# Attention kernel: one PSUM-to-SBUF copy per batch goes from VectorE to ScalarE

## The edit

The copy of the fourth transposed bank (`t3`, k of heads 8 to 15, 128 x 1024 fp16) leaves VectorE's list, where it stood behind `add_x`, and enters ScalarE's, behind exponential 2 and ahead of `squares(..., 1)` and exponential 3. It has a semaphore of its own, `tr3_sb`, for which scores 4 wait and the ring's next user of that bank.

```diff
+        tr3_sb = sem("tr3_sb")
...
-        READER |= {f"q{k}": (qkv_sb, 4, k + 1) for k in range(4)} | {f"t{k}": (tr_sb, 4, k + 1) for k in range(4)}
+        READER |= {f"q{k}": (qkv_sb, 4, k + 1) for k in range(4)} | {f"t{k}": (tr_sb, 3, k + 1) for k in range(3)} | {"t3": (tr3_sb, 1, 1)}
...
+            def copy_last(m):
+                if m is None:
+                    return
+                act.wait_ge(tr_mm, at(m, 4, 4))
+                wait(act, s_mm, at(m, 8, 0))
+                nc.scalar.activation(kT[:, 4:8].rearrange("p a t -> p (a t)"), rb["t3"][:].bitcast(F16), ACT.Copy).then_inc(tr3_sb, 1)
+
...
                 exponential(batch(-1), 2)
+                copy_last(batch(-1))
                 squares(batch(1), 1)
...
-                copy_turned(batch(0), 3)
                 head_sums(batch(1), 0)
...
                 if hp % 4 == 0:
-                    pe.wait_ge(tr_sb, at(m, 4, 2 + hp // 2))
+                    pe.wait_ge(tr_sb, at(m, 3, 2 + hp // 4))
+                if hp == 4:
+                    pe.wait_ge(tr3_sb, at(m, 1, 1))
...
                 if fixed(centre, B - 1):
-                    pe.wait_ge(tr_sb, at((None, B - 1), 4, 2))
+                    pe.wait_ge(tr_sb, at((None, B - 1), 3, 2))
                     head()
```

## What the kernel has to compute

```python
h = modulate(rmsnorm(x, g1, D), scale_msa, shift_msa)
qkv = h @ qkv_w.T + qkv_b
qkv = qkv.reshape(B, N, 3, HEADS, HEAD_DIM).transpose(2, 0, 3, 1, 4)
q, k, v = (qkv[0], qkv[1], qkv[2])
q = rmsnorm(q, qg, HEAD_DIM)
k = rmsnorm(k, kg, HEAD_DIM)
q = q * HEAD_DIM ** (-0.5)
attn = jax.nn.softmax(jnp.einsum('bhqd,bhkd->bhqk', q, k), axis=-1)
o = jnp.einsum('bhqk,bhkd->bhqd', attn, v)
```

## The kernel as it stood

| what | value |
|---|---|
| measured, median of 3 (lowest to highest) | 1321.22 us (1319.32 to 1334.16) |
| profiled execution: its own time / its span | 1321.63 us / 1319.9 us |
| granted TensorE clock, mean share of full speed | 0.987 |
| TensorE busy | 1244.9 us (94%) |
| VectorE busy | 1028.9 us (78%) |
| ScalarE busy | 886.5 us (67%) |
| chain that ended last | PE 81%, DVE 8%, issue 3%, ACT 2% |

### One profiled run, no edit

The page is one execution under the profiler, slowest core; times in us unless marked ns, Lnnn a source line. Parts: engine busy times, 40 slices in busy tenths (PEclk is TensorE's granted clock), DMA queues, the critical chain, the costliest instruction groups (busy, mean ns, idle before and its releaser), DMA issues.

```text
span 1319.9 us, 33576 instructions
## 1 busy us (share of the span) xinstructions
PE 1244.9 (94%) x11835; PEld 711.1 (54%) x11835; DVE 1028.9 (78%) x2358; ACT 886.5 (67%) x1760; POOL 301.6 (23%) x342
## 2 busy tenths in 40 slices
PE   8899878999999999999999999799999999999997
PEld 5788535555555555555555555454444444444443
DVE  4688568889998999999898998676676766666763
ACT  4577257878787787878777787756556565556562
POOL 3378111111221111122111111102121122121121
PEclk9899988999999999999999999999999999999999
DMA  8532112322313232232323222221211111211111
GB/s 171 154 87 60 30 49 73 94 95 84 112 65 117 76 100 88 88 102 74 117 66 110 83 75 83 68 68 45 88 45 45 44 44 47 84 44 44 44 45 37
DMA packets 71034, 100.44 MB, mean 76 GB/s; under 512 B 20153, under 2 KB 48985, under 8 KB 70873
## 3 DMA queue, kind: packets, MB, share of 16 engines
q1 hardware_dynamic: 70968, 99.57, 24.6%
HBM read 57.06 MB, written 23.07 MB: 61 GB/s over the span
## 4 chain that ended last, share of the span: by engine, by line
PE 81%; DVE 8%; issue 3%; DMA 3%; ACT 2%; SPq 1%; POOL 1%; DVEq 0%; ACTq 0%; POOLq 0%
PE scores L1833 17%; PE ring L1424 9%; PE ring L1477 8%; PE heads_out L1465 8%; PE scores L1846 7%; PE heads_out L1846 7%; PE ring L1437 5%; PE scores L1453 4%; PE scores L613 3%; PE ring L1859 2%; PE ring L1406 2%; PE ring L1394 1%; DVE x2s L1291 1%; PE scores L650 1%; PE ring L1870 1%
## 5 line engine op out<-in xcount | busy, mean ns | idle before, releaser
L972 ACT ACTIVATE pt<-scores 128x1024 f32<-128x1024 f32 x256 | 263.4, 1031 | 144.1 <-PE scores L1453 142.6
L1650 ACT ACTIVATE g<-scores,b1s 128x512 f32<-128x512 f32 x144 | 98.4, 686 | 124.3 <-PE scores L1833 123.6
L1424 PE MATMUL ring<-wh,hha 128*128 128x432 f16 x384 | 135.0, 352 | 29.7 <-DVE hha L1175 28.4
L1763 DVE CAST gh<-g 128x512 f16<-128x512 f32 x144 | 71.2, 494 | 112.9 <-ACT g L1650 112.4
L1833 PE MATMUL scores<-hh,wh 128*128 128x512 f16 x432 | 150.8, 379 | 2.7 <-DVE hh L1753 2.1
L1465 PE MATMUL heads_out<-pt,va 128*32 128x256 f32 x2048 | 137.9, 387 | 2.4 <-ACT OT L981 2.4
L1765 DVE TENSOR_TENSOR pt<-g,gh 128x512 f16<-128x512 f32 x144 | 115.5, 802 | 4.9
L1833 PE MATMUL scores<-hl,wh 128*128 128x512 f16 x288 | 109.2, 379 | 0.0
L1833 PE MATMUL scores<-hh,wl 128*128 128x512 f16 x288 | 109.2, 379 | 0.0
L1477 PE MATMUL ring<-oh,wh 128*128 128x256 f16 x384 | 105.6, 275 | 1.9 <-DVE ol L1281 1.9
L1477 PE MATMUL ring<-ol,wh 128*128 128x256 f16 x384 | 104.7, 273 | 0.0
(11 more groups left out here) (268 smaller groups left out, 3110.2 us busy)
## 6 DMA issues: line engine op xcount, KB each, us to landing
recs<-recs_d SPq DMA_DIRECT2D x128, 128.0 KB, 2.7
xs<-x_in SPq DMA_DIRECT2D x32, 384.0 KB, 3.3
x1k<-x SPq DMA_DIRECT2D x32, 384.0 KB, 2.9
x_d<-x2s SPq DMA_DIRECT2D x32, 384.0 KB, 2.4
y_out<-ys SPq DMA_DIRECT2D x32, 256.0 KB, 2.8
Gb<-G SPq DMA_DIRECT2D x64, 96.0 KB, 3.0
xp<-x_d SPq DMA_DIRECT2D x8, 768.0 KB, 4.8
pt<-x_d SPq DMA_DIRECT2D x8, 768.0 KB, 4.7
```

The costliest lines, as they stand in the source:

```text
L972: nc.scalar.activation(pt[hp % 4][:].rearrange("p e k t -> p (e k t)"), SP[hp % 2][:].rearrange("p e n -> p (e n)"), ACT.Exp).then_inc(p_s ...
L1424: mm = nc.tensor.matmul(o[:, 0:432], x[p][:, k, 128 * t:128 * t + 128], w[:, k, c], start=(n == 0), stop=(n == 6))
L1650: nc.scalar.activation(g[j % 3][:], H1[j % 3][:], ACT.Gelu_apprx_tanh, bias=b1[:, j:j + 1], scale=1.0 / WS).then_inc(g_sb, 1)
L1763: nc.vector.tensor_copy(gh[:, j], g[j % 3][:]).then_inc(gh_sb, 1)
```

## Expected

Delays to VectorE's list were taken to lengthen each attention slot, as TensorE stands still at its end for VectorE's low halves. 32 x 0.6 = 19 us on 1321 gave 1340 us, 8 times in 10 between 1326 and 1351.

## On the chip

New time over old: 1.020, so slower.

The changed kernel takes 1351.58 us (median of 4, 1349.06 to 1353.52), against 1323.81 us (median of 4) for the kernel before in the same comparison. The ratio is 1.020, 95% interval 1.016 to 1.024.

A forecast was written before the change was run, and what follows sets the result against it.

The forecast's parts named there:

- The removal buys nearly nothing: VectorE ahead of the scaling of q: without the 0.69 us copy it arrives 0.6 to 0.7 us early and waits for TensorE.
- The copy delays ScalarE by 0.93 us: ScalarE behind exponential 2: a 128 x 1024 pass takes 1.02 us, about 0.93 us start to start, with no pause there.
- The first Newton step of the head norm passes 0.6 us on, and VectorE's list carries it to the end of the slot: VectorE's root wait moves from 511.17 to about 512.1; after two Newton steps (0.53 us) the copy-out starts 0.6 us later, lasting.
- Scores 4 wait for the copy by 0.2 us, which isn't added: TensorE at scores 4: waits an estimated 0.2 us for the new copy, beside the 0.6 us, so not added.
- The sum: Over attention's slots: 32 x 0.6 = 19 us, so 1321 + 19 = 1340 us.
- The strongest way to the other side: Attention slot follows VectorE's total work; ScalarE's delay hides in idle time; about 0.5 us a slot gives 1305 us; faster by over 1%: 0.07.

## Afterwards

### Why the time rose, and where the prediction was right or wrong

**Main cause.** The copy makes ScalarE's list 0.9 us longer ahead of the root of the token norm (`ry`), and VectorE's Newton step `ru` waits for that root. Times here are counted from a slot's first turn, TensorE's first transposes in it. `ry` starts 0.96 us later (12.35 instead of 11.39), 0.27 us of that is a cushion that VectorE had, `ru` starts 0.70 us later, and the slot grows by 0.70 us (21.08 to 21.78). Over 31 slots that is close to 21.5 us, which the traces give between the first and the last copy of q. An extra ScalarE copy that nothing reads, with VectorE's four copies kept, cost 22 us on its own (1347.49 against 1325.23), half a copy cost 6 us, two cost 45 us (1372.73 against 1327.35): one for one beyond the cushion.

ScalarE's late list reaches VectorE once more at the slot's end, through GpSimd: ScalarE writes `stk`, GpSimd subtracts from it, and VectorE's second `hla` ends 0.28 us after GpSimd. The traces rule this out as the cause. GpSimd starts there 0.95 us later in the changed kernel but ends 0.69 us later, which is no more than VectorE's list had already moved; the last section shows the rows.

**"The removal buys nearly nothing."** Right. With the fourth copy left out on both engines the kernel took 1324.78 against 1325.23 us, and VectorE's new idle time of 0.59 us ended with TensorE's QKV product. VectorE's list had met TensorE there just in time: the product ended at 508.96 us and VectorE read it at 509.00. That VectorE is busy for 19.2 us of a 21.08 us slot did not make its 0.69 us worth anything. The Trainium skill, "Perfetto Trace Analysis", section "Optimizing Scalar/DVE Operations", says that moving work to ScalarE may make sense where VectorE is saturated; the trace disagrees for this place, as VectorE was nearly full but its next instruction was due at a time that TensorE set.

**"The copy delays ScalarE by 0.93 us."** Right: the instruction behind it starts 0.90 us after the copy, and `ry` is 0.96 us later. The same section of the Trainium skill says that the write-acknowledgement half of an instruction's profiled access overhead overlaps with the next instruction; the trace agrees in that the copy is 1.02 us long and its successor starts 0.12 us before its end.

**"The first Newton step of the head norm passes 0.6 us on, and VectorE's list carries it to the end of the slot."** This is the step that failed, in its route and its size. At that point VectorE was only 0.44 to 0.52 us late (the copy-out of k and v behind the two Newton steps starts at 9.87 and 9.94 us in alternate slots, instead of 9.42): from the first step's start to the copy-out it took 0.34 or 0.46 us and not the 0.53 of the forecast. VectorE's list carried this delay as far as the sum of squares just ahead of `ru` (11.96 to 11.99 instead of 11.48). There, 3 us later, it takes a second root from the same late list, and the wait for that root made 0.70 us of it. The two routes are alternatives and the later one sets the slot: with that first root moved ahead of the copy the kernel still took 1345.76 us (1325.23 before), and with it moved ahead and no score waiting for ScalarE's copy either, 1348.98 us (1327.35 before). VectorE's 1.26 us wait for that first root (`hy`) is its longest in a slot of the changed kernel and yet not needed for the loss. That 0.6 us a slot came near the 0.70 measured is in part luck: the route it was worked out for gave less, and a handover that had no place in it made up for that. The forecast looked for the first handover behind the inserted work and took the rest of VectorE's list as solid. It had to ask the same question at every later handover.

**"Scores 4 wait for the copy by 0.2 us, which isn't added."** Right not to add it, too small in size: scores 4 start 7.96 and 8.01 us after the first turn in alternate slots instead of 7.61, 0.35 to 0.40 us later. The extra copy without this wait gave 0.65 of the 0.70 us, so 0.05 us a slot at most go with it. The kernel with no fourth copy on either engine has the same alternation (slots of 21.07 and 21.13 us) without any wait for ScalarE's copy, so even these 0.05 us need not be due to scores 4.

**The sum.** The forecast added 32 times 0.6 us, 19 us, to 1321 and said 1340 us, with a range up to 1351. Measured were 28 us between the medians (1351.58 against 1323.81) and a ratio of 1.020 (1.016 to 1.024). The median is thus 0.6 us above the range's upper end, and 1.020 times the 1321 us of the forecast, 1347 us, is inside it. Of this attention gives 21.5 us in the traces. The rest, 6.6 us in the setup and 3.8 us behind the last copy of q in the profiled run, had no term in the sum. In the setup the granted clock was 0.50 from 130 to 150 us, with the same instructions that had 0.91 before. The runs don't tie this to the change. The mean granted clock of a run differs from run to run of one kernel, and the time with it: the kernel before took 1318.87 us at 0.989 and 1331.18 us at 0.976. The changed kernel's four runs had 0.975 to 0.982; the one at 0.976 took 1351.65 us, 20.5 us more than the kernel before at the same clock. So about 21 us go with the change at a like clock, which is what attention gives, and the other 6 or 7 us between the medians go with lower clocks. In the setup the clock falls either way too: with one extra copy it was 0.50 and the first copy of q came at 190.6 us, with two extra copies it was 0.95 and the first copy of q came at 180.3 us. No run took apart what sets it, and whether the change makes the low clock more frequent stays open.

**The strongest way to the other side** was that VectorE's total work sets the slot and that ScalarE's delay hides in its idle 4.5 us. Both halves are refuted: with the fourth copy left out on both engines the time stayed as it was (1324.78 against 1325.23 us), and ScalarE's idle time lies in one piece at the slot's start, 4.34 us ahead of exponential 0 of the changed kernel, where it can't help the work that follows:

```profile
499.59 1.02 ACT L973 ACTIVATE pt<-scores 128x1024 f32<-128x1024 f32 x1 [4.34 <-PE scores L1463]
```

### What to carry to other kernels

An engine with a fifth of each slot idle can still have no room at a given place: read where the idle time lies, and whether the list behind the inserted work runs without a pause up to something that another engine waits for. Follow the delay to every later handover, not only to the first, and subtract the slack at each; the largest one left is the cost where the list behind it runs without a pause, and removing another long wait gave nothing back here (a slot of 21.76 us with that wait removed from the changed kernel, 21.78 with it). And before work is taken from a busy engine, look at what its next instruction waits for: here TensorE's product ended 0.04 us before VectorE read it, so the relief was worth zero.

### What the runs showed of the hardware

The second `hla` (the low half of h) got shorter in the changed kernel, 0.66 instead of 0.92 us, at the same shape. Before, VectorE and GpSimd:

```profile
519.34 0.75 DVE L1250 TENSOR_TENSOR qk<-qk,hr 128x576 f32<-128x576 f32 x1
520.03 0.92 DVE L1172 SCALAR_TENSOR_TENSOR hla<-h,ab,hha 128x256 f16<-128x256 f32 x1
520.97 0.84 DVE L1175 SCALAR_TENSOR_TENSOR hha<-h,ab,hha 32x256 f16<-32x256 f32 x1
```

```profile
519.57 1.10 POOL L954 TENSOR_TENSOR stk<-qk,stk 128x288 f16<-128x288 f32 x1 [8.16 <-ACT stk L1053]
520.63 0.90 POOL L955 TENSOR_TENSOR stk<-qk,stk 128x288 f16<-128x288 f32 x1
```

After, VectorE and GpSimd:

```profile
514.28 0.75 DVE L1259 TENSOR_TENSOR qk<-qk,hr 128x576 f32<-128x576 f32 x1
515.23 0.66 DVE L1181 SCALAR_TENSOR_TENSOR hla<-h,ab,hha 128x256 f16<-128x256 f32 x1 [0.20 <-ACT hha L1027]
515.90 0.84 DVE L1184 SCALAR_TENSOR_TENSOR hha<-h,ab,hha 32x256 f16<-32x256 f32 x1
```

```profile
514.77 0.83 POOL L955 TENSOR_TENSOR stk<-qk,stk 128x288 f16<-128x288 f32 x1 [8.99 <-ACT stk L1061]
515.56 0.90 POOL L956 TENSOR_TENSOR stk<-qk,stk 128x288 f16<-128x288 f32 x1
```

Of the VectorE instructions shown, each `hla` and `hha` ends 0.28 to 0.29 us after the GpSimd subtraction beside it (520.67 and 520.95, 521.53 and 521.81; 515.60 and 515.89, 516.46 and 516.74), whenever it started; the slot's first `hla`, with no GpSimd instruction beside it, takes 0.48 us in both kernels. They look held back until GpSimd is done, so the 0.20 us wait for ScalarE's `hha` in the changed kernel costs nothing: `hla` would have been held anyway. It goes the other way round as well: GpSimd's first subtraction ends 0.57 to 0.58 us after VectorE's `qk` of 0.75 us (520.09 and 515.03), whenever it started, and this holds in all eight traces. Its later start in the changed kernel (17.89 us after the first turn instead of 16.96) thus did not come through to its end. The Trainium skill, "SBUF — State Buffer", section "Who interferes with whom", says that a VectorE instruction with two SBUF inputs contends with a GpSimd instruction that reads SBUF, and that the issue order decides which of two contending instructions blocks; the order of the starts and the ends in these traces agree. No run moved the GpSimd work, so the cause of this is read from the traces and not shown by an experiment.
